# A tower block of a vision transformer on one core: the expert tile is issued between the scores and the products with V

## The chip, the core and the metric

The kernel runs on one core of a Trainium2 chip. The metric is the device time of one execution in microseconds (us), from the profiler's clock on the chip; lower is better. The engines are TensorE (PE; its weight loads are shown apart as PEld), VectorE (DVE), ScalarE (ACT), GpSimd (POOL) and SyncE (SP). Each runs its own queue of instructions in order, and they wait for one another by semaphores.

## The reference, cut to what matters

The input is 16 images of 64 channels, 56 x 56. Every image goes through three layers:

```
h = tok(x)                                # 3x3 patches: W1, relu, W2, sigmoid gate, W3 -> 3136 tokens of 64
h = concat(cls_tok, h)                    # 3137 tokens
a = layernorm(h)
h = h + softmax(a @ a.T / 8) @ a          # attention of the image's tokens among themselves
a = layernorm(h)
e = argmax(softmax(a @ gate_w + gate_b))  # one of 8 experts for each token, with a limit per expert
h = h + prob * (relu(a @ w1[e] + b1[e]) @ w2[e] + b2[e])   # hidden width 256
```

## The kernel before, in words

The images go one after another through two stages, written for each engine: `attention(b)` for image b, and `mix(b)`, which does the end of image b's attention (fold, second norm, routing) together with the token stage of image b+1. The experts of image b-1 are worked off inside image b's attention: the records of tokens lie sorted by expert in HBM, and are loaded in four groups of 8 tiles of 128 records (`frec`).

Attention has 100 steps (STEPS = 4 x 25). Step g is a pair (u, m): u is one of 4 blocks of 785 queries, m one of 25 tiles of 128 keys. Each step:

- TensorE makes the scores of tile g (L736): four matmuls, two halves of 392 and 393 columns, each with kA and kB, into one of two pairs of PSUM banks. Ahead of them it waits until the exponential of step g-2 has read those banks (L732).
- ScalarE takes the exponential in f32 (L1044) and, for g under 16 and where g % 4 is 1 (`twice`), also the f16 rounding of it (L1041). Otherwise VectorE casts it (L1470).
- VectorE takes the low part, f32 less f16 (L1472).
- TensorE makes the products with V of tile k = g-3 (LAG = 3, L764): two parts (high, low) by two halves, four matmuls into banks 4 and 5. Ahead of them it waits for the low part of tile k (L761), and for the first tile of a block of queries also until ScalarE has copied the context of the block before out of the banks (L760, L1033).

The buffers are rings: 3 for the f32 exponentials (ER), 4 for the high and low parts (HR). VectorE waits with tile g until the products of tile g-4 are made (L1468).

The expert work of the image before lies in the odd steps from 17 to 89. Group q (0 to 3) is turned in step TURN_STEPS[q] = 17, 35, 53, 71 (`turn_records`, L689, eight transposes, then the expert numbers are loaded into registers, L691). Then `hidden` follows every second step from TURN_STEPS[q] + 2 for its 8 tiles (L701, six matmuls of 128 columns), ScalarE evacuates each (L1020), and two steps later `result` makes the second layer (L713, L715). ScalarE copies a group's result out (L1026) and the turned records (L1015). VectorE finishes a group in nine parts (L1497 to L1518) in steps TURN_STEPS[q] + 19 to + 27, behind its low part. GpSimd scatters the rows.

The order of TensorE's queue within a step is the order of the loop body in `attention` (L720): scores, turns of keys in early steps, convolutions of the next image in steps 97 and 100, the products with V of tile g-3, and last the expert work. The convolutions and early turns share no step with the expert work.

Of the kernel before, what the change touches and what calls it, by code (L numbers as in the profile page):

```python
# [45 lines left out]
def vit_block_kernel(nc, x, cls_tok, W1, b1, W2, b2, W3, b3, gate_w, gate_b, w1, fb1, w2, fb2, out):  # L46
# [64 lines left out]
    RLAG = 2  # L111
    TURN_STEPS = (17, 35, 53, 71)
    HIDDEN_STEPS = tuple(range(s + 2, s + 2 + 2 * GT, 2) for s in TURN_STEPS)
# [28 lines left out]
    def group(j, size=8):  # L142
        return range(size * j, min(size * j + size, NT))
# [7 lines left out]
    with ExitStack() as ctx:  # L151
# [9 lines left out]
        def bank(k, n=512):  # L161
            return ps[:, 512 * k:512 * k + n]
# [5 lines left out]
        def halves(k):  # L168
            return (ps[:, 512 * (k + 1) - QA:512 * (k + 1)], 0, QA), (ps[:, 512 * (k + 1):512 * (k + 1) + QB], QA, QB)
# [214 lines left out]
        def settle(eng):  # L384

            eng.sem_inc(s_settled, 1)
# [214 lines left out]
        def _(pe):  # L601
# [4 lines left out]
            def conv(t, c):  # L606

                if c >= 1:
                    pe.wait_ge(s_h1, t * NCP + c)
                for kt, (which, r, q) in enumerate(WINDOW):  # L610
                    for a in range(2):
                        r0 = r + CROWS * (2 * c + a)
                        last = nc.tensor.matmul(bank(CONV_BANK, CN)[C * a:C * a + C], w1p[:, kt, :],  # L613
                                                (xpa, xpb)[which][:, r0:r0 + CROWS, q:q + W],
                                                start=kt == 0, stop=kt == KT - 1)
                last.then_inc(s_conv, 1)
# [30 lines left out]
            def turn_tokens(t, c):  # L647

                pe.wait_ge(s_sum, t * NCP + (c + 1))
                if not c:  # L650
                    pe.wait_ge(s_cst, 1)
                settle(pe)
                for k in range(tiles_after(c - 1) if c else 0, tiles_after(c)):
                    j = k // 8
                    if k % 8 == 0 and j >= 2:

                        pe.wait_ge(s_hev, t * NG + (j - 1))
                        settle(pe)
                    last = nc.tensor.transpose(bank(TOKEN_BANK[j % 2])[:, D * (k % 8):D * (k % 8 + 1)],
                                               sums[:, P * k:P * k + P], ident[0:D, 0:D])  # L660
                    if k % 8 == 7 or k == NT - 1:
                        last.then_inc(s_w3, 1)


            def turn(t, j):

                pe.wait_ge(s_v3, t * NPART + TURN_PART[j] + 1)
                if j >= 2:

                    pe.wait_ge(s_ka, t * (2 * NG) + 2 * j)  # L670
                for a in range(2):
                    dst = bank(TURN_BANK[j][a]).bitcast(F16)
                    for i, k in enumerate(group(j)):
                        last = nc.tensor.transpose(dst[:, P * i:P * i + P], v3[:, k, D * a:D * a + 2 * D],
                                                   ident16[:, :])
                    last.then_inc(s_ta, 1)


            def turn_records(i, p, r):

                if r == 0:

                    pe.wait_ge(s_ej, 2 * i + (1 if p == 0 else 2))
                    settle(pe)
                pe.wait_ge(f_ld[r], i * 32 + (p * 16 + 16))
                settle(pe)
                dst = bank(FH_BANK).bitcast(F16)
                for t in range(GT):
                    last = nc.tensor.transpose(dst[:, P * t:P * t + P], frec16[:, r, t, :], ident16[:, :])  # L689
                last.then_inc(f_t, 1)  # L690
                return nc.values_load_multi_w_load_instructions(  # L691
                    ej[0:1, bass.ds(p * HT + r * GT, GT)], engines=[pe.engine], min_val=0, max_val=E - 1,
                    skip_runtime_bounds_check_because="clamped on the chip to 0..E-1")[1]

            def hidden(i, p, r, t, expert, at=FH_BANK):
                if t == 0:

                    pe.wait_ge(f_te, i * 4 + p * 2 + (r + 1))
                for f in range(NF):
                    for w in range(WP):  # L700
                        last = nc.tensor.matmul(bank(at)[:, P * f:P * f + P],  # L701
                                                fw1[:, w, bass.ds(expert * FF + P * f, P)],
                                                fx[:, r, P * t:P * t + P], start=w == 0, stop=w == WP - 1)
                last.then_inc(f_m, 1)

            def result(i, p, r, t, expert, at=FY_BANK):
                pe.wait_ge(f_ma, i * FT + p * HT + (r * GT + t + 1))
                if t == 0:

                    pe.wait_ge(f_ye, FROM + i * 4 + (p * 2 + r))  # L710
                dst = bank(at)[:, D * t:D * t + D]
                for f in range(NF):
                    nc.tensor.matmul(dst, fh[:, t % 2, f, :], fw2[:, bass.ds(expert * (NF * D) + D * f, D)],  # L713
                                     start=f == 0, stop=False)
                last = nc.tensor.matmul(dst, ones3[:, :], fb2p[:, bass.ds(expert * D, D)], start=False, stop=True)  # L715
                if t == GT - 1:
                    last.then_inc(f_y, 1)


            def attention(b, more):  # L720
                base = b * STEPS

                pe.wait_ge(s_ka, b * (2 * NG) + 2)
                settle(pe)
                for g in range(STEPS + LAG):
                    if g < STEPS:
                        u, m = divmod(g, NT)
                        if g in KEYS_AT:
                            pe.wait_ge(s_ka, b * (2 * NG) + KEYS_AT[g])
                        if g >= 2:  # L730

                            pe.wait_ge(s_exp, base + (g - 1))  # L732

                        for dst, off, n in halves(2 * (g % 2)):
                            for keys in (kA, kB):
                                last = nc.tensor.matmul(dst, kA[:, P * m:P * m + P],  # L736
                                                        keys[:, u * UQ + off:u * UQ + off + n],
                                                        start=keys is kA, stop=keys is kB)
                        last.then_inc(s_sc, 1)
                    if g == 1:  # L740
                        turn_tokens(b, NCP - 1)
                    if g in LATE_TURN:
                        turn(b, LATE_TURN[g])
                    if more and g in EARLY_CONV:
                        if EARLY_CONV[g] == 0:
                            pe.wait_ge(s_pad, b * PADS + PADS)
                        conv(b + 1, EARLY_CONV[g])
                    if more and g == EARLY_LOGITS:

                        pe.wait_ge(s_exp, base + STEPS)  # L750
                        tap_logits(b + 1, 0)
                    if g >= LAG:
                        k = g - LAG
                        u, m = divmod(k, NT)
                        if k == 0:

                            pe.wait_ge(s_hev, (b + 1) * NG)
                        if m == 0:

                            pe.wait_ge(s_cev, FROM + b * NU + u)  # L760
                        pe.wait_ge(s_el, FROM + base + (k + 1))  # L761
                        for part in (eh, el):
                            for dst, off, n in halves(4):
                                last = nc.tensor.matmul(dst, v3[:, m, 0:2 * D], part[:, k % HR, off:off + n],  # L764
                                                        start=m == 0 and part is eh, stop=m == NT - 1 and part is el)
                        last.then_inc(s_pv, 1)
                    for q in range(4):
                        if g - RLAG in HIDDEN_STEPS[q]:
                            t = HIDDEN_STEPS[q].index(g - RLAG)
                            result(b, q // 2, q % 2, t, experts[t])  # L770
                        if g == TURN_STEPS[q]:
                            experts = turn_records(b, q // 2, q % 2)
                        if g in HIDDEN_STEPS[q]:
                            t = HIDDEN_STEPS[q].index(g)
                            hidden(b, q // 2, q % 2, t, experts[t])

            def last_group(p, r):
                experts = turn_records(B, p, r)
# [794 lines left out]
```

## Time and profile before

| | |
|---|---|
| median of 3 runs | 4215.96 us (4214.09 to 4217.9) |
| profiled execution | 4217.4 us |
| its span, first to last instruction | 4215.6 us |
| mean granted TensorE clock | 0.956 of 2.4 GHz |
| busy: TensorE, VectorE, ScalarE, GpSimd | 3799.3, 3471.4, 2924.2, 1314.0 us |
| chain that ended last | TensorE 59%, VectorE 23%, ScalarE 10%, issue 7% |

A matmul's end is modelled: one of 393 columns is shown with 0.33 us, while the next one starts 0.167 us after it. Idle time that the profile shows before a matmul is therefore shorter than the stall by about that much, and starts are the better measure. In a line of the timeline "x4" means four instructions drawn as one stretch.

### The profile page before, as it was taken

The page shows a single profiled execution, that of the slowest core. Times are in us where ns is not written, and L with a number is a line of the kernel's source. Part 1 is how long each engine was busy: PE and PEld are TensorE (multiplying, and loading weights), DVE is VectorE, ACT ScalarE, POOL GpSimd, SP SyncE. Part 2 cuts the span into 40 slices and gives each one's busy share as a digit, 9 for nine tenths or more (in the row PEclk, how much of TensorE's full clock was granted, in tenths as well). Part 3 has the DMA queues.
Part 4 walks back from the last instruction along what each step waited for, and adds up shares of the span by engine and source line. Part 5 has one row for each costly group of instructions (what it writes and reads, how often), then busy time and mean ns, then how long its engine had stood idle before and what let it go on. Part 6 is the DMA issues. An engine that isn't in the chain of part 4 may idle for free.

```text
span 4215.6 us, 76041 instructions
## 1 busy us (share of the span) xinstructions
PE 3799.3 (90%) x26064; PEld 2264.8 (54%) x26064; DVE 3471.4 (82%) x5742; ACT 2924.2 (69%) x5922; POOL 1314.0 (31%) x1068
## 2 busy tenths in 40 slices
PE   7998989899898998989899898999989899898974
PEld 2655646465464655646465464645646465464653
DVE  7878879788897979879788897979879788897972
ACT  5858768586775858768586775858678586776842
POOL 1123305142241523305142241523305142241426
PEclk9999999999999999999999999999999999999986
DMA  5000203021030301203021030200203021030001
GB/s 98 12 19 25 49 8 67 18 55 29 10 59 16 61 23 27 50 9 61 15 49 26 7 54 14 55 20 20 44 9 55 14 44 26 5 51 14 19 22 30
DMA packets 174775, 136.04 MB, mean 32 GB/s; under 512 B 78463, under 2 KB 153675, under 8 KB 174408
## 3 DMA queue, kind: packets, MB, share of 16 engines
q0 software_dynamic: 43728, 76.65, 10.3%
q1 hardware_dynamic: 129990, 53.55, 5.1%
q8 instruction: 226, 3.70, 0.4%
q10 hardware_dynamic: 690, 0.98, 0.1%
q14 instruction: 141, 1.16, 0.1%
HBM read 89.84 MB, written 60.40 MB: 36 GB/s over the span
## 4 chain that ended last, share of the span: by engine, by line
PE 59%; DVE 23%; ACT 10%; issue 7%; POOL 1%; DMA 0%; SPq 0%; DVEq 0%; POOLq 0%; ACTq 0%
PE ps L764 18%; PE ps L736 16%; DVE att L1472 6%; PE ps L613 5%; PE ps L627 4%; PE ps L713 4%; DVE att L1470 4%; PE ps L701 3%; PE ps L642 3%; ACT att L1044 2%; PE ps L793 2%; DVE flat L1204 2%; ACT att L1041 2%; ACT th L936 2%; DVE st L1169 1%
## 5 line engine op out<-in xcount | busy, mean ns | idle before, releaser
L1472 DVE TENSOR_TENSOR att<-att 128x785 f16<-128x785 f32 x1600 | 1552.6, 977 | 160.6 <-ACT att L1044 104.0
L1044 ACT ACTIVATE att<-ps 128x785 f32<-128x785 f32 x1600 | 1329.5, 832 | 170.7 <-PE ps L736 125.6
L764 PE MATMUL ps<-att,v 128*128 128x393 f16 (+1 forms) x6400 | 1347.9, 333 | 63.4 <-ACT ctxT L1033 31.8
L736 PE MATMUL ps<-kA 128*128 128x393 f16 (+1 forms) x3200 | 1059.5, 331 | 34.8 <-ACT att L1044 19.3
L736 PE MATMUL ps<-kB,kA 128*128 128x393 f16 (+1 forms) x3200 | 1058.9, 331 | 0.0
L575 POOL DMA_INDIRECT out_dram<-fo,fidx x560 | 678.0, 1211 | 1094.5 <-DVE fo L1518 845.2
L764 PEld LDWEIGHTS ps<-att,v 128*128 128x128 f16 x6400 | 605.9, 98 | 576.3 <-DVE att L1472 83.4
L563 POOL DMA_INDIRECT expert_records<-rec,slot x400 | 486.2, 1216 | 1225.4 <-DVE slot L1375 1108.4
L1470 DVE CAST att<-att 128x785 f16<-128x785 f32 x1008 | 591.0, 586 | 94.7 <-ACT att L1044 52.9
L1041 ACT ACTIVATE att<-ps 128x785 f16<-128x785 f32 x592 | 494.3, 835 | 153.6 <-PE ps L736 144.3
L936 ACT ACTIVATE th<-ps,b2c 128x784 f32<-128x784 f32 x320 | 286.9, 913 | 284.9 <-PE ps L628 159.6
L1020 ACT ACTIVATE flat<-ps,fbias 128x128 f32<-128x128 f32 x1120 | 351.3, 369 | 167.0 <-PE ps L701 165.2
L736 PEld LDWEIGHTS ps<-kA 128*128 128x128 f16 x3200 | 313.1, 98 | 264.9 <-ACT att L1044 50.1
L736 PEld LDWEIGHTS ps<-kB,kA 128*128 128x128 f16 x3200 | 312.3, 98 | 173.2 <-issue 5.4
L713 PEld LDWEIGHTS ps<-fw,flat 128*128 128x128 f32 x2240 | 329.1, 193 | 39.3 <-issue 2.0
L1044 ACT ACTIVATION_READ_ACCUMULATOR att<-ps 128x1 f32 x1600 | 331.4, 207 | 0.0
L627 PE MATMUL ps<-h,w2p 64*128 64x392 f32 x640 | 310.8, 574 | 22.3 <-ACT th L936 22.3
L642 PE MATMUL ps<-flat,w3p 128*64 128x392 f32 x1280 | 314.3, 589 | 10.1 <-ACT flat L943 10.1
L713 PE MATMUL ps<-fw,flat 128*128 x2240 | 313.2, 262 | 0.0
L628 PE MATMUL ps<-h,w2p 64*128 64x392 f32 x640 | 311.5, 576 | 0.0
L1204 DVE SCALAR_TENSOR_TENSOR flat<-th,xpa 128x784 f32<-128x784 f32 x256 | 243.6, 972 | 80.3 <-ACT th L936 76.6
L701 PE MATMUL ps<-flat,fw 128*128 128x128 f16 x3360 | 290.0, 221 | 14.1 <-ACT flat L1015 14.1
(193 smaller groups left out, 3598.9 us busy)
## 6 DMA issues: line engine op xcount, KB each, us to landing
frec<-expert_records SPq DMA_DIRECT2D x70, 528.0 KB
xpa<-in_x_dram POOLq DMA_DIRECT2D x30, 784.0 KB, 12.1
xpb<-in_x_dram POOLq DMA_DIRECT2D x30, 784.0 KB, 19.8
out_dram<-rec SPq DMA_DIRECT2D x16, 768.0 KB
out_dram<-fo,fidx POOLq DMA_INDIRECT x560
expert_records<-rec,slot POOLq DMA_INDIRECT x400
expert_records<-fillrec POOLq DMA_DIRECT2D x1, 2112.0 KB, 14.0
att<-in_L_ffn_w_dram SPq DMA_DIRECT2D x2, 512.0 KB
```

What stands on the lines that cost most here:

```text
L563: nc.gpsimd.indirect_dma_start(recs, bass.IndirectOffsetOnAxis(slot[:, t:t + 1].bitcast(U32), 0), rec[:, t, :], None, bounds_check=FT * P ...
L575: nc.gpsimd.indirect_dma_start(out_rows, bass.IndirectOffsetOnAxis(fidx[:, r, t:t + 1].bitcast(U32), 0), fo[:, r, D * t:D * t + D], None, ...
L627: nc.tensor.matmul(taps(k)[:, 0:CN], w2p[0:C, kt, :], h1[0:C, c % HB, :], start=True, stop=True)
L642: last = nc.tensor.matmul(bank(SUM_BANK, CN)[D * a:D * a + D], w3p[:, kt, :], prod[:, n % PR, CN * a:CN * a + CN], start=kt == 0, stop=kt ...
L701: last = nc.tensor.matmul(bank(at)[:, P * f:P * f + P], fw1[:, w, bass.ds(expert * FF + P * f, P)], fx[:, r, P * t:P * t + P], start=w == ...
L713: nc.tensor.matmul(dst, fh[:, t % 2, f, :], fw2[:, bass.ds(expert * (NF * D) + D * f, D)], start=f == 0, stop=False)
L736: last = nc.tensor.matmul(dst, kA[:, P * m:P * m + P], keys[:, u * UQ + off:u * UQ + off + n], start=keys is kA, stop=keys is kB)
L764: last = nc.tensor.matmul(dst, v3[:, m, 0:2 * D], part[:, k % HR, off:off + n], start=m == 0 and part is eh, stop=m == NT - 1 and part is el)
L1041: nc.scalar.activation(eh[:, g % HR, :], pair(2 * (g % 2)), ACT.Exp, scale=float(D) ** -0.5)
L1044: nc.scalar.activation(e32[:, g % ER, :], pair(2 * (g % 2)), ACT.Exp, scale=float(D) ** -0.5, accum_out=rs[:, m, u:u + 1]).then_inc(s_exp, 1)
L1470: nc.vector.tensor_copy(eh[:, g % HR, :], e32[:, g % ER, :]).then_inc(s_eh, 1)
L1472: nc.vector.tensor_tensor(el[:, g % HR, :], e32[:, g % ER, :], eh[:, g % HR, :], ALU.subtract).then_inc(s_el, 1)
```

## The change

In TensorE's `attention` the block with the expert work moves up, from behind the products with V to just behind the turns. The new order within a step is: scores, early turns, expert work (result of the tile of step g-2, turning of a group, hidden layer of the next tile), convolutions of the next image, products with V. No other engine's program is edited, and no wait is added or taken away.

```diff
                     if g in LATE_TURN:
                         turn(b, LATE_TURN[g])
-                    if more and g in EARLY_CONV:
...
-                    if g >= LAG:
-                        k = g - LAG
...
-                        pe.wait_ge(s_el, FROM + base + (k + 1))
...
-                        last.then_inc(s_pv, 1)
                     for q in range(4):
                         if g - RLAG in HIDDEN_STEPS[q]:
                             t = HIDDEN_STEPS[q].index(g - RLAG)
                             result(b, q // 2, q % 2, t, experts[t])
                         if g == TURN_STEPS[q]:
                             experts = turn_records(b, q // 2, q % 2)
                         if g in HIDDEN_STEPS[q]:
                             t = HIDDEN_STEPS[q].index(g)
                             hidden(b, q // 2, q % 2, t, experts[t])
+                    if more and g in EARLY_CONV:
...
+                    if g >= LAG:
+                        k = g - LAG
...
+                        pe.wait_ge(s_el, FROM + base + (k + 1))
+                        for part in (eh, el):
...
+                        last.then_inc(s_pv, 1)
```

## Rows read from the trace of the kernel before

**Rows 1.** The page: span, each engine's busy time and share, one costly group.

```profile
span 4215.6 us, 76041 instructions
...
PE 3799.3 (90%) x26064; PEld 2264.8 (54%) x26064; DVE 3471.4 (82%) x5742; ACT 2924.2 (69%) x5922; POOL 1314.0 (31%) x1068
...
L1470 DVE CAST att<-att 128x785 f16<-128x785 f32 x1008 | 591.0, 586 | 94.7 <-ACT att L1044 52.9
```

**Rows 2.** Busy time by stretch, steps 17 to 89 of image 4, in four groups.

```profile
core 0: us, PE busy (x) PEld busy (x) DVE busy (x) ACT busy (x) POOL busy (x), PEclk, DMA share, GB/s
...
1183.92:1215.81 31.89, 31.04 (x241) 20.73 (x240) 29.20 (x41) 26.47 (x61) 14.12 (x13) 1.00 0.63 103
...
sum 126.73, PE 123.15 PEld 82.79 DVE 118.95 ACT 103.28 POOL 62.25; mean PE 30.79 PEld 20.70 DVE 29.74 ACT 25.82 POOL 15.56
```

**Rows 3.** The waits of the whole run: total us, times, longest.

```profile
ACT flat L1020 <- PE ps L701: 165.2, 301, 1.2
...
PEld ps L764 <- DVE att L1472: 83.4, 153, 1.9
...
PEld ps L764 <- ACT ctxT L1033: 50.6, 48, 1.2
...
PE ps L689 <- DMA frec<-expert_records: 32.6, 1, 32.6
```

**Rows 4.** Timeline of TensorE, steps 66 and 67 (start, duration in us).

```profile
1208.13 0.83 PE L764 MATMUL ps<-att,v 128*128 128x393 f16 x4
1208.80 0.33 PE L736 MATMUL ps<-kA 128*128 128x393 f16 x1
...
1209.61 0.51 PE L764 MATMUL ps<-att,v 128*128 128x393 f16 x2
```

**Rows 5.** Timeline of TensorE, steps 47 and 48.

```profile
1173.15 0.33 PE L736 MATMUL ps<-kB,kA 128*128 128x392 f16 x1
1174.30 0.84 PE L764 MATMUL ps<-att,v 128*128 128x393 f16 x4 [0.81 <-DVE att L1472]
...
1175.73 0.33 PE L736 MATMUL ps<-kA 128*128 128x393 f16 x1
...
1176.40 0.33 PE L764 MATMUL ps<-att,v 128*128 128x393 f16 x1
```

**Rows 6.** Timeline of VectorE, low parts of tiles 44 and 45.

```profile
1173.26 0.98 DVE L1472 TENSOR_TENSOR att<-att 128x785 f16<-128x785 f32 x1
...
1174.76 0.97 DVE L1472 TENSOR_TENSOR att<-att 128x785 f16<-128x785 f32 x1
```

**Rows 7.** Timeline of ScalarE, copy of the context (step 52) to step 54.

```profile
1184.26 0.81 ACT L1033 COPY ctxT<-ps 128x785 f32<-128x785 f32 x1
...
1187.84 0.88 ACT L1044 ACTIVATE att<-ps 128x785 f32<-128x785 f32 x1
```

**Rows 8.** Timeline of TensorE, products of tiles 50 and 75.

```profile
1185.12 0.84 PE L764 MATMUL ps<-att,v 128*128 128x393 f16 x4 [0.38 <-ACT ctxT L1033]
...
1229.55 0.84 PE L764 MATMUL ps<-att,v 128*128 128x393 f16 x4 [0.85 <-ACT ctxT L1033]
```

**Rows 9.** Timeline of VectorE, its waits at tiles 36, 53 and 54.

```profile
1156.69 0.57 DVE L1470 CAST att<-att 128x785 f16<-128x785 f32 x1 [0.20 <-ACT att L1044]
...
1186.63 0.98 DVE L1472 TENSOR_TENSOR att<-att 128x785 f16<-128x785 f32 x1 [0.38 <-ACT att L1044]
1188.84 0.57 DVE L1470 CAST att<-att 128x785 f16<-128x785 f32 x1 [1.23 <-ACT att L1044]
```

**Rows 10.** VectorE's waits for ScalarE from 1156 to 1253 us.

```profile
DVE att L1470 <- ACT att L1044: 3.0, 6, 1.2
DVE att L1472 <- ACT att L1044: 0.8, 2, 0.5
```

**Rows 11.** Timeline of VectorE, low part of tile 63.

```profile
1207.09 0.98 DVE L1472 TENSOR_TENSOR att<-att 128x785 f16<-128x785 f32 x1
```

**Rows 12.** Register operations of the hidden layer: ns min/median/max, first and last start.

```profile
L701 PEldq FUSED_REGOPS  x3360: 46/46/46, 113.5 to 4188.8; - x198
```

More of the change, by code:

```diff
@@ L743, in attention @@
                         turn(b, LATE_TURN[g])
+                    for q in range(4):
+                        if g - RLAG in HIDDEN_STEPS[q]:
+                            t = HIDDEN_STEPS[q].index(g - RLAG)
+                            result(b, q // 2, q % 2, t, experts[t])
+                        if g == TURN_STEPS[q]:
+                            experts = turn_records(b, q // 2, q % 2)
+                        if g in HIDDEN_STEPS[q]:
+                            t = HIDDEN_STEPS[q].index(g)
+                            hidden(b, q // 2, q % 2, t, experts[t])
                     if more and g in EARLY_CONV:
@@ L766, in attention @@
                         last.then_inc(s_pv, 1)
[L767 to L775, printed above, removed]
             def last_group(p, r):
```

## The prediction

> **What bounds the kernel now.** I read the page's busy shares first. TensorE is busy for 90% of the span, VectorE for 82% [rows 1], but a share over the whole span hides which stage is bound by what. The change lies only in attention, in the 37 odd steps from 17 to 89 of each image, so I cut one typical image (image 4 of 0 to 15) into four groups of 18 steps [rows 2]. The reader is to see that both engines are nearly full there: in 126.73 us TensorE shows 123.15 busy and VectorE 118.95, while ScalarE with 103.28 has room. TensorE's granted clock is 1.00, so no clock is at stake.
>
> Then I read the waits [rows 3]. TensorE's weight loads of L764, the products with V, waited 83.4 us for VectorE's low parts and 50.6 us for ScalarE's copies of the context, over 16 images. ScalarE waited 165.2 us for the hidden layer (L701). That is the largest wait that the edit touches, and a trap: in most of these steps ScalarE isn't what the others wait for.
>
> Last I read single steps. I call the scores of step g S(g), the expert tile X(g), the products with V of tile k V(k) (they run in step k+3), and VectorE's low part of tile k D(k). Scores, and products with V, take 0.667 us each where nothing waits (1208.13 to 1208.80 in [rows 4]). An expert step adds 0.75 us: in step 47 V(44) starts at 1174.30 and S(48) at 1175.73, with X(47) between, and 1.43 - 0.667 = 0.76 [rows 5]. A pair of steps therefore takes 4 x 0.667 + 0.75 = 3.42 us of TensorE. With S(47)'s last matmul starting at 1173.15 and lasting 0.167 before the next can start, V(44) could have begun at 1173.32. It began at 1174.30, just after D(44) ended (1173.26 + 0.98 = 1174.24) [rows 5, 6]. That 0.98 us stall, in front of the expert tile, is the sort that the edit can fill.
>
> **What the edit does, part by part.** No instruction is added or removed, and on TensorE's queue only two things change places in 37 steps of each image: V(k) with its wait for D(k), and the expert work (six matmuls of the hidden layer, five of the result; in steps 17, 35, 53 and 71 eight transposes, a wait for the loaded group and a load of registers, beside the last result of the group before). No other queue, SyncE's and GpSimd's included, is edited.
>
> Moved ahead: each expert tile by up to 0.667 us and by the stall in front of V(k). Its own waits are no new stall. The hidden layer's evacuation of step g-2 is followed by a whole step g-1; the group's load was waited for once in the run, 32.6 us [rows 3], in the tail that isn't edited. ScalarE's 165.2 us get shorter. I cost that at nothing by itself, because the next scores come no earlier by it; what covers it is TensorE's own work up to S(g+1).
>
> Moved behind: V(k) by up to 0.75 us. What is queued behind its wait for D(k) is now only S(g+1), no longer X(g) too. Who waits for V(k)? D(k+4) reuses its buffer, but S(k+4), which D(k+4) needs in any case, stands behind V(k) in both orders: no cost. The copies of the context need V(24), V(49), V(74). V(49) is in an even step. The other two are in steps 27 and 77; in step 77 V(74) would end 0.75 + 0.667 = 1.42 us after S(77), while ScalarE has two exponentials of up to 0.88 us [rows 7] and an evacuation ahead of the copy, over 2 us; in step 27 it has one exponential, but the evacuation that it waited for comes earlier. Cost 0.
>
> Stalls that can be filled, in front of V in an odd step, in this image: before V(16) 0.27, V(20) 0.35, V(44) 0.97, V(50) 0.54, V(62) 0.63, V(64) 0.14, in all 2.9 us (rows of V(44), V(50) and V(64) stand for the six, [rows 4, 5, 8]; the idle time in brackets there is 0.17 short of the stall, since the matmul before is drawn past the start of a next one). Stalls in front of V in an even step stay, as V(75)'s in step 78, which waits for a copy of the context, 1.0 us [rows 8]. Filling a stall isn't yet a gain: VectorE must finish D(k) earlier too, and it can do so only by as much as it stood waiting for ScalarE before. Those places are few. From step 16 to 1156.69 VectorE runs without a pause, then waits 0.20 us, then 0.38 and 1.23 us at steps 53 and 54 [rows 9], and 0.40, 0.48, 0.35, 0.47 and 0.32 between steps 70 and 90, eight waits and 3.8 us in all [rows 10]. So I follow the chain:
>
> Steps 17 to 36. TensorE fills 0.27 and 0.35, but VectorE can start its cast of step 36 only 0.20 earlier. All later D are 0.20 earlier.
>
> Steps 44 to 52. X(47) fills the stall. V(44) starts at 1174.10, so S(48) at 1174.10 + 0.667 = 1174.77 in place of 1175.73. V(45) then needs D(45): it ended at 1174.76 + 0.97 = 1175.73 [rows 6], less 0.20, plus 0.05 for the signal, 1175.58, in place of 1176.40. The gain is 0.82 and no later wait takes it back up to S(52).
>
> Steps 52 to 54. ScalarE works without a pause from the copy of the context at 1184.26 to the exponential at 1187.84 [rows 7]. The whole run starts 0.82 earlier with S(52). VectorE's room is now 0.20 + 0.38 + 1.23 = 1.81, more than 0.82, so D(54) and all behind it are 0.82 earlier. TensorE meanwhile fills V(50)'s 0.54 and is over 1.3 us ahead, and gives that back:
>
> Steps 62 to 67. V(63), in an even step, waits now for nothing (1208.13), but D(63) ended at 1208.06 just before [rows 4, 11], so V(63) can be only 0.82 earlier. V(64) waited 0.14 for D(64); X(67) now stands ahead of it. Gain 0.82 + 0.14 = 0.96.
>
> Steps 67 to the end. TensorE runs without a wait to step 78, where the copy of the context moves along with S(77). VectorE's waits at steps 70 and 72 give the room. 0.96 stays to the end of attention, and from there TensorE's convolutions and the products of the next image follow at once.
>
> Sum: 0.96 x 16 images = 15.4 us. The profiled execution took 4217.4 us (span 4215.6), so it would take 4202.0. The median of the three runs, 4215.96, is 1.4 us under it, so I predict 4200.6.
>
> The trace of before can't show three things. The change of weights from hidden layer to V: lower bound 0, since scores follow the hidden layer without a gap now and use a stationary tile of the same shape as V; upper bound one register operation, 0.046 us, uncovered [rows 12]; I take 0. VectorE's casts take 0.57 us in [rows 9] but 586 ns in the mean [rows 1], since a few are stretched; 54 casts in these steps x 0.016 = 0.9 us an image, of which another phase could save or cost half; I take 0. How the shift meets the mix stage: between -0.3 and +0.3 us an image; I take 0.
>
> **A rule of the Trainium skill.** The row shows VectorE 94% busy in these steps and the weight loads 82.79 of 126.73 us, 65% [rows 2]. The Trainium skill, page Perfetto Trace Analysis, section Identifying the Most-Contended Engine, says that matmul busy time misjudges TensorE, to go by its weight loads' share instead, and to work first on the engine of highest occupancy. By that, VectorE is the one and a new order on TensorE brings nothing, 4216.0. The steps of [rows 5] speak against it, as TensorE runs back to back; VectorE's pauses in [rows 9] are the part of it that I do take over, as the ceiling.
>
> **The rivals.** (a) VectorE sets everything. For it: 94% busy, and it does cap the gain in steps 17 to 36. Then only V(64)'s 0.14 is left: 2.2 us, 4213.7. Against it: pauses of 1.23 us in every image, 16 alike. (b) Every filled stall is kept: 2.9 x 16 = 46 us, 4169.6. For it: VectorE's pauses from step 36 to 90 sum to 3.8 us an image [rows 10]. Against it: they lie behind the stalls of V(16) and V(20) and at V(63) there is none. (c) Slower: TensorE's sequencer. An expert tile brings nine register operations of 46 ns (six of them for the hidden layer, 3360 in 560 tiles [rows 12]), and at a group's start a register load; these now stand in front of V's dispatch. If one such operation were left uncovered each time, 0.046 x 37 x 16 = 27.2 us, that is 4216.0 + 27.2 - 15.4 = 4227.8. The point from which it decides is 0.96 / 37 = 0.026 us a tile. Against it: after the stall in step 47 the same operations ran behind only one V and the tile, and left no gap; now they have scores in front of them. (d) The edit moves nothing that matters since ScalarE's evacuation of the hidden layer is the true brake: it would give much of 165.2 us back, 4050 to 4150. Its waits of 0.5 us end while TensorE is at other work; I give it almost nothing.
>
> **How the numbers follow.** Forecast 0.72, (a) 0.13, (b) with (d) 0.08, (c) 0.07. The forecast's own spread: without the 0.20 of step 36 and the 0.14 it is 0.62 x 16 = 10 us; with the mix or the casts falling well it is 1.6 x 16 = 26 us. About 0.2%, 8.4 us, is what a measurement of this kernel can tell from no change. The range reaches from (a)'s neighbourhood, 4212, down to 4184 (2.0 us an image, between forecast and (b)). Faster by over 0.2%: 0.80; within it: 0.14; slower: 0.06.
>
> **What would show it.** Right: expert matmuls between scores and V; V(44)'s wait nearly gone and a short one before V(43) or V(45); VectorE's 1.23 us before step 54 cut to about 0.4; V(63) with a wait of some 0.6 in place of V(62)'s; V(75)'s 1.0 unchanged; images 0.9 to 1.0 shorter, all in steps 36 to 70. ScalarE's wait for L701 falls from 165.2 to near nothing without more gain. Wrong: gaps above 0.06 us between hidden layer and V (rival c), VectorE's pauses unchanged (a), or 2 us and more an image (b).

## The result, and the profile after

| | before | after |
|---|---|---|
| median | 4216.93 us (4 runs, 4214.09 to 4218.59) | 4183.05 us (4 runs, 4181.05 to 4184.97) |
| profiled execution | 4217.4 us, span 4215.6 | 4184.97 us, span 4183.2 |
| TensorE busy | 3799.3 us | 3804.5 us |
| mean granted clock | 0.956 | 0.956 |

The changed kernel takes 0.992 of the time of the kernel before (95% interval 0.9903 to 0.9937): 33.9 us less, where 15.4 were forecast. It lies 1 us below the stated range.

The page of the changed kernel: span, busy times, the chain that ended last, and the groups that answer to those of before. L773 is now the products with V.

```profile
span 4183.2 us, 76041 instructions
...
PE 3804.5 (91%) x26064; PEld 2272.1 (54%) x26064; DVE 3465.9 (83%) x5742; ACT 2886.8 (69%) x5922; POOL 1327.9 (32%) x1068
...
PE 55%; DVE 27%; issue 9%; ACT 8%; POOL 1%; DMA 0%; SPq 0%; DVEq 0%; POOLq 0%; ACTq 0%
...
L1044 ACT ACTIVATE att<-ps 128x785 f32<-128x785 f32 x1600 | 1327.3, 832 | 313.4 <-PE ps L736 263.2
...
L1470 DVE CAST att<-att 128x785 f16<-128x785 f32 x1008 | 591.4, 587 | 84.2 <-ACT att L1044 47.2
...
L1020 ACT ACTIVATE flat<-ps,fbias 128x128 f32<-128x128 f32 x1120 | 349.8, 370 | 32.3 <-PE ps L701 32.1
```

TensorE's and VectorE's busy times changed by 5 us each, up and down. ScalarE's fell by 37 us without less work: the durations of its 5922 instructions sum to 3386.8 us before and 3386.3 after. The page counts time in which two of them are drawn over each other once, and that time grew from 463 to 500 us, as they now follow each other more closely. The chain that ended last went 4% of the span from TensorE to VectorE. ScalarE's wait for the hidden layer fell from 165.2 us [rows 3] to 32.1, and most of what it no longer waits there it now waits for scores: 263.2 us, against 125.6 in the page of before. That is the shape of a wait that was not on the path; the run with the last group of steps, below, tests it.

The waits of the whole run of the changed kernel (total us, times, longest):

```profile
PEld ps L773 <- DVE att L1472: 60.7, 126, 1.9
...
PEld ps L773 <- ACT ctxT L1033: 30.0, 32, 1.2
```

They were 83.4 and 50.6 us [rows 3]: 43 us less waiting ahead of V, and 16 of the 48 waits for the context are gone, the ones of step 53.

**Where the time went.** I cut the span at the first scores matmul of steps 17 and 99 of each image, whose starts stand in the timeline, and add the pieces:

| stretch | before | after | difference |
|---|---|---|---|
| start to image 0's first scores | 77.8 | 77.8 | 0 |
| image 0, steps 0 to 17 | 32.3 | 34.1 | +1.8 |
| steps 17 to 99, 16 images | 2305.5 | 2284.9 | -20.6 |
| step 99 to the next image's step 17, 15 times | 1625.5 | 1611.4 | -14.1 |
| after the last step 99 | 174.5 | 175.0 | +0.5 |
| span | 4215.6 | 4183.2 | -32.4 |

Only the third row holds edited steps. The fourth, 14 us, comes from instructions in which nothing was changed.

How the gain of image 4 grows, counted from the scores of step 17 (the start of S(g) before, less that after; us):

| scores of step | 24 | 27 | 29 | 35 | 48 | 49 | 54 | 56 | 66 | 67 | 68 to 99 |
|---|---|---|---|---|---|---|---|---|---|---|---|
| gain | 0.62 | 0.36 | 0.88 | 0.55 | 1.31 | 1.16 | 1.71 | 1.31 | 1.93 | 1.18 | 1.34 |

Each group of steps fills more than it keeps, and what is left at its end stays: 0.55, then 0.61 and 0.18 more.

Busy time by stretch, steps 17 to 99 of image 4, first the kernel before:

```profile
core 0: us, PE busy (x) PEld busy (x) DVE busy (x) ACT busy (x) POOL busy (x), PEclk, DMA share, GB/s
1120.62:1264.79 144.17, 140.59 (x1062) 92.21 (x1062) 134.62 (x201) 115.44 (x262) 66.15 (x53) 1.00 0.25 50
```

and the kernel after:

```profile
1112.05:1254.87 142.82, 140.85 (x1061) 92.61 (x1061) 134.19 (x201) 113.32 (x262) 67.28 (x53) 1.00 0.25 51
```

This image is 1.35 us shorter there, with a granted clock of 1.00 in both.

**Step 47 as it is now.** The timeline of TensorE of the changed kernel, steps 47 and 48 of image 4:

```profile
1164.04 0.33 PE L736 MATMUL ps<-kB,kA 128*128 128x392 f16 x1
1164.20 0.55 PE L713 MATMUL ps<-fw,flat 128*128 x4
1164.59 0.19 PE L715 MATMUL ps<-fb2p,ones 128*128 x1
1164.62 0.50 PE L701 MATMUL ps<-flat,fw 128*128 128x128 f16 x6
1165.18 0.84 PE L773 MATMUL ps<-att,v 128*128 128x393 f16 x4
1165.86 0.33 PE L736 MATMUL ps<-kA 128*128 128x393 f16 x1
...
1166.66 0.84 PE L773 MATMUL ps<-att,v 128*128 128x393 f16 x4
```

The expert tile stands between scores and V. V(44)'s stall of 0.98 us [rows 5] is down to 0.22 (1165.18 against 1164.62 + 6 x 0.056, the time from one start to the next in the hidden layer), and V(45) now has 0.13. Further on, V(63) and V(75):

```profile
1198.38 0.84 PE L773 MATMUL ps<-att,v 128*128 128x393 f16 x4 [0.58 <-DVE att L1472]
...
1219.64 0.67 PE L773 MATMUL ps<-att,v 128*128 128x393 f16 x3 [0.85 <-ACT ctxT L1033]
```

V(63) waited for nothing before [rows 4]; it waits 0.74 us now, so what was filled at V(50) and V(62) is given back, part of it here. V(75) has its old wait [rows 8].

Another part goes in step 55, inside the expert tile:

```profile
1178.40 0.90 PE L701 MATMUL ps<-flat,fw 128*128 128x128 f16 x6
```

The same six matmuls take 0.50 us in step 47: here each starts 0.12 to 0.17 us after the one before, and not 0.056. This is so in step 55 of every image (0.38 us in the mean) and by 0.14 us in step 19, and in neither step in the kernel before. What holds them is not shown. The fall from 1.71 to 1.31 in the table stands in this place. Since V(63) waits for VectorE further on, I count it at nothing, which no run shows by itself.

### The profile page after: what moved, and what is told of

Same layout as the page of the kernel before. It is cut to its first block, busy times and chain, and to the rows that moved or that the text cites. A ratio compares the mean times of both kernels' runs of the same rounds, so it can differ in the third digit from the quotient of the medians.

```text
span 4183.2 us, 76041 instructions
## 1 busy us (share of the span) xinstructions
PE 3804.5 (91%) x26064; PEld 2272.1 (54%) x26064; DVE 3465.9 (83%) x5742; ACT 2886.8 (69%) x5922; POOL 1327.9 (32%) x1068
## 3 DMA queue, kind: packets, MB, share of 16 engines
q14 instruction: 141, 1.16, 0.1%
## 4 chain that ended last, share of the span: by engine, by line
PE 55%; DVE 27%; issue 9%; ACT 8%; POOL 1%; DMA 0%; SPq 0%; DVEq 0%; POOLq 0%; ACTq 0%
PE ps L773 17%; PE ps L736 15%; DVE att L1472 7%; PE ps L613 5%; DVE att L1470 5%; PE ps L627 4%; PE ps L713 3%; PE ps L701 3%; PE ps L642 2%; PE ps L793 2%; DVE flat L1204 2%; ACT att L1044 2%; ACT th L936 2%; ACT att L1041 1%; DVE st L1169 1%
## 5 line engine op out<-in xcount | busy, mean ns | idle before, releaser
L1044 ACT ACTIVATE att<-ps 128x785 f32<-128x785 f32 x1600 | 1327.3, 832 | 313.4 <-PE ps L736 263.2
L773 PE MATMUL ps<-att,v 128*128 128x393 f16 (+1 forms) x6400 | 1346.3, 333 | 37.6 <-DVE att L1472 18.2
L575 POOL DMA_INDIRECT out_dram<-fo,fidx x560 | 700.0, 1250 | 1055.8 <-DVE fo L1518 804.2
L773 PEld LDWEIGHTS ps<-att,v 128*128 128x128 f16 x6400 | 585.8, 98 | 457.0 <-DVE att L1472 60.7
L1020 ACT ACTIVATE flat<-ps,fbias 128x128 f32<-128x128 f32 x1120 | 349.8, 370 | 32.3 <-PE ps L701 32.1
L627 PE MATMUL ps<-h,w2p 64*128 64x392 f32 x640 | 304.4, 564 | 22.2 <-ACT th L936 22.2
L701 PE MATMUL ps<-flat,fw 128*128 128x128 f16 x3360 | 298.1, 222 | 14.5 <-ACT flat L1015 14.1
L628 PE MATMUL ps<-h,w2p 64*128 64x392 f32 x640 | 304.8, 565 | 0.0
```

Of the source, the lines that this page charges most:

```text
L575: nc.gpsimd.indirect_dma_start(out_rows, bass.IndirectOffsetOnAxis(fidx[:, r, t:t + 1].bitcast(U32), 0), fo[:, r, D * t:D * t + D], None, ...
L627: nc.tensor.matmul(taps(k)[:, 0:CN], w2p[0:C, kt, :], h1[0:C, c % HB, :], start=True, stop=True)
L701: last = nc.tensor.matmul(bank(at)[:, P * f:P * f + P], fw1[:, w, bass.ds(expert * FF + P * f, P)], fx[:, r, P * t:P * t + P], start=w == ...
L1044: nc.scalar.activation(e32[:, g % ER, :], pair(2 * (g % 2)), ACT.Exp, scale=float(D) ** -0.5, accum_out=rs[:, m, u:u + 1]).then_inc(s_exp, 1)
```

## The experiments

The theory after reading both traces: (A) the order saves 1.35 us an image, 0.56 of it by the first group of steps, since VectorE was starved at tiles 36 to 38 by 0.56 us and not by 0.20; (B, the forecast's) 0.20 there; and for the rest, that it is the granted clock between step 99 and step 17, against the rival that the order earns it all. In every experiment "17 to 99" is the sum over 16 images, 2305.5 us before, and "99 to 17" that over 15, 1625.5 us before.

### One group of steps at a time

The edit of the first four: the new place for some steps, the old one for the others.

```diff
+                    if EARLY_TILE(g):
+                        expert_work(g)
                     if more and g in EARLY_CONV:
...
                         last.then_inc(s_pv, 1)
+                    if not EARLY_TILE(g):
+                        expert_work(g)
```

with `EARLY_TILE(g)` as `g < 36`, `36 <= g < 53`, `53 <= g < 71` and `g >= 71`.

> The expert tile goes ahead of the products with V only in the odd steps 17 to 35; the other steps stay as before. Measured in one image from the first scores of step 17 to the first scores of step 99 (144.17 us before, 142.82 after). Theory A (VectorE was starved at tiles 36 to 38 by 0.56 us in all, so all that TensorE saved up to there is kept): 0.56 us an image, 143.6. Theory B (my forecast: VectorE can take only 0.20 us): 0.2 us, 143.97. For the whole kernel: if time is simply additive, 16 x 0.56 = 9 us less than before, about 4208 (A) or 4214 (B); if the granted clock at the start of each image's attention decides, steps 0 to 17 stay near 34.6 us in some images and fall to 32.7 in others, and the total can be up to 30 us off that sum.

> The expert tile goes first only in the odd steps 37 to 51. Theory A: X(47) fills V(44)'s stall and the gain is what V(45) then allows, 0.62 us an image from step 17 to step 99, 143.55; it passes through ScalarE to tile 54, where VectorE stood waiting for 1.2 us. Theory B (my forecast's share for this group): 0.6 as well, since it needs no help from the first group. A theory in which VectorE sets everything: under 0.1. Whole kernel, additive: 10 us less, about 4207; with the clock of the first steps up to 30 us off that.

> The expert tile goes first only in the odd steps 53 to 69. Here the stalls ahead of V(50), V(62) and V(64) are 0.54, 0.63 and 0.14 us. Theory A: V(50)'s and V(62)'s are filled and given back at V(63), which VectorE's low part allows no sooner; only V(64)'s 0.14 stays: 144.03 from step 17 to 99, with a new wait of some 0.7 before V(63). The rival that each filled stall is kept: 1.3 us, 142.9. Whole kernel: 2 us less by A, 21 by the rival, apart from the clock.

> The expert tile goes first only in the odd steps 71 to 89. There is no stall in front of V in an odd step there, only V(75)'s 1.0 us in step 78. Theory A: nothing, 144.17 from step 17 to 99, although ScalarE's waits for the hidden layer go in this quarter (about a quarter of 165 us). The rival that ScalarE's wait for the hidden layer is the brake: a quarter of its 165 us, some 40 us less for the kernel. Whole kernel by A: as before, within 3 us.

Steps 17 to 99 of image 4, busy time by stretch, first group:

```profile
1114.16:1257.77 143.61, 140.64 (x1061) 92.36 (x1061) 134.44 (x201) 115.06 (x262) 65.62 (x53) 1.00 0.25 51
```

second group:

```profile
1116.80:1260.35 143.55, 140.75 (x1062) 92.21 (x1061) 134.54 (x201) 114.90 (x262) 67.22 (x53) 1.00 0.25 51
```

third group:

```profile
1119.34:1263.34 144.00, 140.70 (x1062) 92.55 (x1062) 134.24 (x201) 114.79 (x262) 66.73 (x53) 1.00 0.25 51
```

last group:

```profile
1120.53:1264.66 144.13, 140.58 (x1061) 92.19 (x1061) 134.59 (x201) 114.78 (x262) 66.13 (x53) 1.00 0.26 50
```

| early tile in | image 4, us less than 144.17 | 17 to 99 | 99 to 17 | median | ratio, interval |
|---|---|---|---|---|---|
| steps 17 to 35 | 0.56 | 2296.8 | 1613.4 | 4195.79 | 0.9949, 0.9933 to 0.9966 |
| 37 to 51 | 0.62 | 2295.5 | 1624.6 | 4206.81 | 0.9977, 0.9965 to 0.9988 |
| 53 to 69 | 0.17 | 2302.7 | 1615.7 | 4203.45 | 0.9968, 0.9955 to 0.998 |
| 71 to 89 | 0.04 | 2304.7 | 1625.9 | 4216.91 | 1.0002, 0.9992 to 1.0011 |
| all (the change) | 1.35 | 2284.9 | 1611.4 | 4183.05 | 0.992, 0.9903 to 0.9937 |

Theory A's four numbers were 0.56, 0.62, 0.14 and 0; their sum and the change agree, 1.39 and 1.35. Theory B's 0.20 for the first group falls. In the third group the new wait before V(63) is there too, as forecast:

```profile
1206.82 0.84 PE L781 MATMUL ps<-att,v 128*128 128x393 f16 x4 [0.58 <-DVE att L1482]
```

The last group shows that ScalarE's wait for the hidden layer is worth nothing in these steps: the wait of its line (L1030 in that kernel) is 133.0 us, 32 less than 165.2, and the time is the same.

```profile
ACT flat L1030 <- PE ps L704: 133.0, 239, 1.2
```

The totals don't follow the attention's part. The third group's kernel saves 2.8 us in steps 17 to 99, and its median is 12.6 us lower (11.5 in the profiled span); 9.8 us of that lies between step 99 and step 17.

### A delay put in

> The changed kernel with 6 unread matmuls of 512 columns (1.28 us) in step 92 of each image, which brings each image's length back to about that of before while the order stays. If times simply add, it is 16 x 1.3 = 20 us slower than the changed kernel, about 4204. If the phase of the clock decides what the first 17 steps cost, it goes back to where the kernel before was, 32 to 34 us slower, near 4216, with 34.5 us in steps 0 to 17 of nearly every image.

> The kernel before with 6 unread matmuls (1.28 us) in step 92 of each image. If times add: 16 x 1.25 = 20 us slower, 4236. If the length of an image decides in which phase the clock meets the first steps, the stretch from step 99 to step 17 changes from its steady 108.3 us too, and the total lies away from 4236, between 4205 and 4250.

The edit, in either kernel:

```diff
+                    if g == 92:
+                        for _ in range(6):
+                            nc.tensor.matmul(bank(FH_BANK), kA[:, 0:P], kA[:, 0:512], start=True, stop=True)
                     if g >= LAG:
```

| kernel | 17 to 99 | 99 to 17 | median | ratio to before, interval |
|---|---|---|---|---|
| before, with delay | 2323.2 (+17.7) | 1608.5 (-17.0) | 4218.02 | 1.0004, 0.9994 to 1.0013 |
| after, with delay | 2302.8 (+17.9 on after) | 1619.7 (+8.3 on after) | 4208.1 | 0.998, 0.997 to 0.9989 |

This is the strongest run of the set. The useless work makes steps 17 to 99 of the kernel before 17.7 us longer, and the kernel is not measurably slower: the unchanged stretch from step 99 to step 17 gave 17 us back. From one step 17 to the next it is 252.5 to 252.6 us from image 8 on, in the kernel before and in the delayed one alike. The delayed changed kernel has an attention 2.7 us shorter than before and was 8 us faster, and 11 of its 16 images took 34.5 us and more for steps 0 to 17 (5 in the changed kernel, 15 in the kernel before). The 25 us that the delay cost it lie between the two numbers on record (20 and 33), nearer to plain adding, so this run alone does not decide.

What differs in the unchanged stretch is where the low clock lies. Busy time by stretch of image 8: from step 99 of image 7 to step 17, then the 12 us up to the first scores, then 6 to 14 us behind them. The column behind POOL is the granted clock. Before:

```profile
2022.58:2130.77 108.19, 91.88 (x532) 45.41 (x530) 78.88 (x152) 64.28 (x103) 13.21 (x9) 0.92 0.06 14
2084.28:2096.28 12.00, 7.39 (x49) 3.31 (x46) 11.09 (x27) 5.29 (x8) 0.00 (x0) 0.86 0.01 1
2102.28:2110.28 8.00, 5.76 (x32) 3.67 (x33) 7.58 (x13) 6.09 (x10) 0.00 (x0) 0.57 0.00 0
```

The kernel before with the delay:

```profile
2024.74:2131.81 107.07, 91.83 (x531) 45.29 (x530) 78.07 (x152) 64.06 (x103) 12.96 (x9) 0.92 0.06 14
2086.98:2098.98 12.00, 7.99 (x43) 3.55 (x44) 11.16 (x25) 4.88 (x7) 0.00 (x0) 0.72 0.00 0
2104.98:2112.98 8.00, 6.97 (x43) 4.40 (x44) 7.50 (x15) 6.69 (x12) 0.00 (x0) 0.79 0.01 2
```

The changed kernel:

```profile
2006.97:2113.13 106.16, 90.95 (x532) 44.48 (x530) 78.84 (x152) 64.02 (x103) 13.20 (x9) 0.94 0.06 14
2068.30:2080.30 12.00, 7.96 (x42) 3.55 (x43) 11.16 (x25) 4.88 (x7) 0.00 (x0) 0.72 0.01 1
2086.30:2094.30 8.00, 6.95 (x43) 4.42 (x44) 7.49 (x15) 6.70 (x12) 0.00 (x0) 0.79 0.00 0
```

TensorE idles 3.8 us ahead of the token turns and 3.3 us in step 3 in the kernel before, and towards the end of each idle time or just behind it the clock falls from 2.4 to 1.2 GHz for a while. In the kernel before 15 of 16 images are at the low clock for longer in the second place (0.57), where the scores and products of the first tiles are, and for less time in the first (0.86). In 14 images of the delayed kernel and 10 of the changed one it is the other way round, and step 3's idle time is about 2.1 us. A third low stretch stands some 20 us ahead of the first scores. In image 8 the three sum to 17.1 us in the kernel before and in the delayed one: only their places differ, and the second order is 1.1 us cheaper. The image shown of the changed kernel has 13.7 us at the low clock, as 3 of its 15 have; they are the ones of 106.1 and 106.2 us. The Trainium skill, page TensorE: Matmul & The Clock Gate, section "What's actually happening", says that by default the array's clock is throttled and that sustained activity releases it; the trace agrees, as two of an image's three low stretches set in around the idle times of 3.3 and 3.8 us, and none lies in the dense steps 17 to 99, which have 1.00.

The kernel before is steady in this: from image 2 on each needs 108.2 to 108.4 us from step 99 to step 17. The delayed one is as steady at 107.1 to 107.3. The changed kernel takes 106.1 to 109.0 in a mixture, mean 107.4. So a change of an image's length changes which of these the next one gets; by what rule is not shown.

### The idle times filled

> The kernel before, with 12 matmuls of 512 columns that nobody reads (2.6 us at full clock) put into the 3.4 us in which TensorE waits in step 3 for the keys' second part. They test whether the granted clock, which fell after that idle time in image 4 and 0.5 was granted around steps 4 to 6, is what makes steps 0 to 17 take 34.6 or 32.7 us. If so: the clock stays at 1.00 there, steps 0 to 17 take at most 32.7 us in all images, and the kernel is 16 x 1.9 = 30 us faster than before, some 4187. If the clock isn't the cause, the time is as before or longer by up to 16 x 2.6 = 41 us.

> The changed kernel with the same 12 matmuls. If the edit's own gain is the 1.35 us an image between steps 17 and 99, and the rest of the 34 us came from the clock of steps 0 to 17, then this one is 16 x 1.35 = 21 to 22 us faster than the kernel before with the same matmuls, not 34, and all images are alike. If the 34 us are all the order's own, the distance stays 34.

> The kernel before with unread matmuls of 512 columns in both long idle times of TensorE ahead of and in the first steps: 14 (3.0 us at full clock) in the 3.8 us wait for the token sums, 12 in the 3.4 us wait of step 3. If these idle times are why a lower clock is granted there, the clock should stay at 1.00 from there through step 17, and all images should be alike: the stretch from step 99 of one image to step 17 of the next, 108.3 us before, should become 106 to 107 and the kernel some 4190 to 4205. If clock isn't it: as before or slower.

> The changed kernel with the same unread matmuls in both places. With the clock's part equal in both, the distance to the kernel before with the same matmuls should be the order's own gain, 20.6 to 22 us (1.35 us an image, less in a few); the rival that the order itself earns all 34 us says 34.

The edits: the first in step 3, the second, with a wait for ScalarE's gates (`s_th`) put in ahead of it, before the token turns (only the kernels filled in both places). The products are read by nobody.

```diff
+                    if g == 3:
+                        for _ in range(12):
+                            nc.tensor.matmul(bank(ROUTER_BANK), kA[:, 0:P], kA[:, 0:512], start=True, stop=True)
...
+                    pe.wait_ge(s_th, t * (NCP * KT) + NCP * KT - 1)
+                    for _ in range(14 if post else 0):
+                        nc.tensor.matmul(bank(0), kA[:, 0:P], kA[:, 0:512], start=True, stop=True)
                     turn_tokens(t, NCP - 2)
```

| kernel | median | ratio to before, interval |
|---|---|---|
| before, filled in step 3 | 4212.37 | 0.9995, 0.9985 to 1.0005 |
| after, filled in step 3 | 4189.6 | 0.9939, 0.9922 to 0.9955 |
| before, filled in both places | 4203.99 | 0.9973, 0.9962 to 0.9985 |
| after, filled in both places | 4183.67 | 0.9919, 0.9906 to 0.9933 |

The kernel before, filled in both places, image 8 (same three stretches):

```profile
2011.48:2119.03 107.55, 94.06 (x557) 45.33 (x555) 78.89 (x152) 64.18 (x103) 13.19 (x9) 0.97 0.06 14
2073.05:2085.05 12.00, 9.23 (x62) 3.94 (x59) 11.09 (x27) 5.42 (x8) 0.00 (x0) 1.00 0.00 0
2091.05:2099.05 8.00, 7.12 (x51) 4.00 (x49) 7.73 (x13) 8.00 (x16) 0.00 (x0) 1.00 0.00 0
```

The filling does what it should to the clock: 1.00 in both places. My 30 us for the filling in step 3 were a miss: it gives the kernel before 4 us in the median, within the interval of nothing, with runs from 4205 to 4223 us. In its profiled execution, the fastest of ten, steps 0 to 17 of images 1 to 15 did shrink, from 518.6 to 499.9 us; why most executions kept so little is open. Both places together give the kernel before 13 us. The changed kernel gets nothing from either filling (4189.6 and 4183.67 against 4183.05). The point of the pairs is their distance: 22.8 us and 20.3 us between medians, near the 20.6 of steps 17 to 99, and not 34. Drawn again at random from the runs, the distances lie from 17.6 to 29.4 and from 16.2 to 28.2 (95%): both hold 20.6, neither holds 34. The images were not made all alike: with step 3 filled, the stretch from step 99 to 17 is 7.2 us longer in sum in the changed kernel's profiled execution. With both places filled that stretch still takes 106.0 to 108.9 us in both kernels, with a low clock left some 20 us ahead of the first scores, and it happened to be 5 us longer in sum in the profiled execution of the changed kernel. So the split into 20.6 and the rest is shown by the attention's stretches and supported by the medians of the pairs; a kernel in which the clock's part is exactly nothing wasn't run.

### Two that should beat it

> The changed kernel with one more change on ScalarE: in steps 27, 52 and 77 the copy of the context goes ahead of the evacuation of the hidden layer. Theory: V(75) in step 78 waits 1.0 us for that copy, which stands behind two exponentials and the evacuation (0.63 us for its two parts); V(74) ends about 0.45 us before the copy's earliest start. The stall falls from 1.0 to some 0.45, so 0.5 us an image and 8 to 9 us for the kernel, apart from the clock of the first steps. Rival: the evacuation, now later, holds the exponential or the next result and gives it back: no change.

> The changed kernel with the context's copy ahead of the evacuation of the hidden layer and the unread matmuls in both places. If both effects are real and add: 7 us less than the changed kernel with these matmuls. It would be the fastest version so far, near 4165 to 4175.

The edit on ScalarE:

```diff
+                    if m == LAG - 1 and u:
+                        context_out(u - 1)
                     for q in range(4):
                         if g == TURN_STEPS[q]:
                             records_out(b, q // 2, q % 2)
...
-                    if m == LAG - 1 and u:
-                        context_out(u - 1)
```

ScalarE's timeline in step 77, the changed kernel:

```profile
1217.46 0.82 ACT L1044 ACTIVATE att<-ps 128x785 f32<-128x785 f32 x1
...
1218.26 0.63 ACT L1020 ACTIVATE flat<-ps,fbias 128x128 f32<-128x128 f32 x2
1218.76 0.83 ACT L1033 COPY ctxT<-ps 128x785 f32<-128x785 f32 x1
```

and with the copy first:

```profile
1215.09 0.82 ACT L1044 ACTIVATE att<-ps 128x785 f32<-128x785 f32 x1
...
1215.88 0.81 ACT L1033 COPY ctxT<-ps 128x785 f32<-128x785 f32 x1
1216.58 0.65 ACT L1020 ACTIVATE flat<-ps,fbias 128x128 f32<-128x128 f32 x2
```

with TensorE's products behind it:

```profile
1216.75 0.68 PE L773 MATMUL ps<-att,v 128*128 128x393 f16 x3 [0.34 <-ACT ctxT L1033]
```

From the last exponential's start to the copy's start it was 1.30 us and is 0.79; V(75)'s idle time fell from 0.85 to 0.34. Steps 17 to 99 take 2277.1 us, 7.8 less (0.5 an image, as expected). The median is 4176.79, ratio to before 0.9907 (0.9891 to 0.9924). With both fillings it is 4173.43, ratio 0.9893 (0.9878 to 0.9908), 10.2 us under the changed kernel with the fillings where 7 were expected, and the fastest of the set, though its interval overlaps that of the copy alone.

## Why the forecast was wrong

**What held.** The sign, and the mechanism: the tile fills stalls in front of V in odd steps, VectorE's pauses limit how much of it is kept, what is filled at V(50) and V(62) is given back (in step 55 and at V(63)), the last group of steps brings nothing, V(75)'s wait stays, ScalarE's 165.2 us were off the path, and no gap came between hidden layer and V beyond VectorE's. Rival (d) falls. Rival (c) falls as to the total, though a gap of its kind came inside the expert tile of step 55. The casts, taken at 0, are at 587 ns in the mean against 586, so that term held too. Steps 17 to 99 gained 20.6 us. My chain had 0.20, 0.62 and 0.14 for the three groups; measured in image 4 were 0.55, 0.61 and 0.18.

One reading had no effect on the sum: V(25)'s wait for the context, in an even step, did not stay as it was but fell from 0.92 to 0.40 us; V(31), waiting for VectorE, gave 0.33 of it back.

**First step that failed: "VectorE can start its cast of step 36 only 0.20 earlier".** I took the waits that the lists show for ScalarE and passed over shorter pauses just behind, and one of 0.20 us that the list puts down to VectorE's own L1502. The timeline of VectorE of the kernel before, tiles 37 and 38 (the cast of tile 36 is in [rows 9]):

```profile
1158.19 0.22 DVE L1497 TENSOR_SCALAR fstale<-frec,oldest 128x8 f32<-128x8 f32 x1
1158.51 0.98 DVE L1472 TENSOR_TENSOR att<-att 128x785 f16<-128x785 f32 x1
1159.40 0.22 DVE L1502 TENSOR_TENSOR fidx<-fstale,frec 128x8 int32<-128x8 f32 x1
1159.83 0.57 DVE L1470 CAST att<-att 128x785 f16<-128x785 f32 x1 [0.20 <-DVE fidx L1502]
```

and of the changed kernel, from the cast of tile 36:

```profile
1147.82 0.57 DVE L1470 CAST att<-att 128x785 f16<-128x785 f32 x1
...
1149.31 0.22 DVE L1497 TENSOR_SCALAR fstale<-frec,oldest 128x8 f32<-128x8 f32 x1
1149.57 0.98 DVE L1472 TENSOR_TENSOR att<-att 128x785 f16<-128x785 f32 x1
1150.46 0.17 DVE L1502 TENSOR_TENSOR fidx<-fstale,frec 128x8 int32<-128x8 f32 x1
1150.71 0.57 DVE L1470 CAST att<-att 128x785 f16<-128x785 f32 x1
```

From L1497's start to the cast's it was 1.64 us and is 1.40. Counted from the scores of step 17 (1120.62 and 1112.05), the cast of tile 36 starts 0.3 us earlier and that of tile 38 0.55, not 0.20, and the first group alone kept 0.56. The 0.36 difference runs through the whole chain: 0.96 + 0.36 = 1.32, measured 1.35. One expected sign was also worked out wrongly from my own numbers: the pause at tile 54 went from 1.23 to 1.09 us, not to 0.4. By my own figures the pauses at tiles 53 and 54, 1.61 us together, had to shrink only by what ScalarE gained beyond VectorE, 0.82 - 0.20 = 0.62, to 0.99; measured are 1.09, all of it at tile 54. And the gain did not come in steps 36 to 70 alone: 0.55 of it stands by step 35.

```profile
1179.11 0.57 DVE L1470 CAST att<-att 128x785 f16<-128x785 f32 x1 [1.09 <-ACT att L1044]
```

**Second step that failed, the larger: "how the shift meets the mix stage: between -0.3 and +0.3 us an image; I take 0", and before it "no clock is at stake".** The clock is 1.00 in the edited steps, and I looked no further. But 0.956 over the span says that it is low somewhere, and it is low where a shorter image meets it in another phase. That term measured -14.1 us over 15 stretches, -0.94 each, and +1.8 in image 0. The bound had no row under it; rows of the granted clock just ahead of and behind the first scores (0.86 and 0.57) would have shown that the clock is low there, though not by how much a shift moves it.

The rest is small: 15.4 forecast, 5.2 more from the first error (20.6), 12.3 outside the edited steps (14.1 less 1.8), where the low clock moved, -0.5 in the tail, in all 32.4 of the profiled span. That the 12.3 are the clock's is what the delays and the filled pairs speak for; a kernel at full clock throughout was not run.

## What to carry to other kernels

When an engine has two blocks of work in one step and one of them waits while the other is ready, put the ready one first; what it brings is not the stall that it fills but the room that the next engine has, counted from every pause of it, short ones too. Where the clock is below full anywhere in a repeated loop, a change of a microsecond in the loop's length can move the total by as much again, as here in both directions (17 us given back to the kernel before, 8 more taken from the changed one). Compare the untouched stretches of both traces first, and read a part's worth from its own stretch rather than from the total.

## What I had not expected of the hardware

Six added matmuls in each image, 1.3 us, which made steps 17 to 99 17.7 us longer in all, cost the kernel before 0.7 us in the median (ratio 1.0004, interval 0.9994 to 1.0013): the low clock then lay in a cheaper place in each of 14 images. And the kernel before had held one costly pattern (108.2 to 108.4 us) through 14 images in a row, which the changed kernel holds in only some.
